# Four-stage image kernel: the first scan's B and C rows kept in fp32 and spread by one matmul each

## The diff under test

The B and C rows of the first scan stay fp32 in `bc_rows` (64 rows). One fp32 matmul over 64 rows spreads a state. The selector is fp32, 64 rows, and made by 16 copies out of the identity table, after the table `mid` has landed and after `diag_D`. The projections give 64 columns in place of 128. The second scan computes as before, with `split` and `left` of one row set.

```diff
-        split = sb("split", [P, 2, L], BF16)
-        rest = sb("rest", [P, 2, L], BF16)
-        left = sb("left", [P, 2, L])
-        c_sb = sb("c_sb", [P, L])
-        sel0 = sb("sel0", [P, NS, P], BF16)
+        split = sb("split", [P, L], BF16)
+        left = sb("left", [P, L])
+        bc_rows = sb("bc_rows", [64, 2, L])
+        sel0 = sb("sel0", [64, NS, P])
...
-            pool.wait_ge(loaded["early"], 16)
-            pool.tensor_tensor(sel0[:], W["pick16"].unsqueeze(2).to_broadcast([P, NS, P]),
-                               W["same_chunk"].unsqueeze(1).to_broadcast([P, NS, P]), ALU.mult).then_inc(const["sel0"], 1)
             pool.wait_ge(loaded["mid"], 16)
             pool.tensor_scalar(diag_D[0][:], W["ident"], W["l0_D"], None, ALU.mult).then_inc(const["diag0"], 1)
-            split_c_pool(pool)
+            for n in range(NS):
+                ins = pool.tensor_copy(sel0[:, n, :].rearrange("p (c d) -> p c d", c=CHUNKS),
+                                       W["ident"][0:64, n:64:NS].unsqueeze(2).to_broadcast([64, CHUNKS, DI]))
+            ins.then_inc(const["sel0"], 1)
             drive_pool(pool, 0)
...
-                w = W[("l0_wB", "l0_wC")[g]] if s == 0 else W["l2_wBC"]
-                pe.matmul(bank(MAMBA_BANK["parts"][g]), w, u[:], start=True, stop=True).then_inc(m["parts_ps"], 1)
+                w = W[("l0_wB", "l0_wC")[g]][:, 0:64] if s == 0 else W["l2_wBC"]
+                pe.matmul(bank(MAMBA_BANK["parts"][g], w.shape[1]), w, u[:], start=True, stop=True).then_inc(m["parts_ps"], 1)
...
             if s == 0:
-                pe.matmul(out, sel0[0:64, n, :], split[0:64, which, :], start=True, stop=False)
-                return pe.matmul(out, sel0[:, n, :], rest[:, which, :], start=False, stop=True)
-            return pe.matmul(out, sel2[:, which * NS + n, :], split[:, 0, :], start=True, stop=True)
+                return pe.matmul(out, sel0[:, n, :], bc_rows[:, which, :], start=True, stop=True)
+            return pe.matmul(out, sel2[:, which * NS + n, :], split[:], start=True, stop=True)
...
-                act.copy(c_sb[:], bank(MAMBA_BANK["parts"][1])).then_inc(m["c_copied"], 1)
-                act.copy(split[:, 1, :], bank(MAMBA_BANK["parts"][1])).then_inc(m["c_high"], 1)
+                act.copy(bc_rows[:, 1, :], bank(MAMBA_BANK["parts"][1], 64)).then_inc(m["c_rows"], 1)
...
-            dve.tensor_copy(split[:, 0, :], bank(MAMBA_BANK["parts"][0])).then_inc(m["high"], 1)
-            dve.wait_ge(m["high"], nth(s, "high", 1))
-            dve.tensor_tensor(left[:, 0, :], bank(MAMBA_BANK["parts"][0]), split[:, 0, :], ALU.subtract).then_inc(m["left"], 1)
-            dve.wait_ge(m["left"], nth(s, "left", 1))
             if s == 0:
-                dve.tensor_copy(rest[:, 0, :], left[:, 0, :]).then_inc(m["second"], 1)
-                dve.wait_ge(m["second"], nth(s, "second", 1))
-                dve.tensor_tensor(rest[0:64, 0, :], left[0:64, 0, :], rest[0:64, 0, :], ALU.subtract).then_inc(m["third"], 1)
-            else:
...
+                dve.tensor_copy(bc_rows[:, 0, :], parts[0:64]).then_inc(m["b_rows"], 1)
+                return
```

More of the change, by code:

```diff
@@ L193, in build @@
         xs_ready = {s: sems(f"xs{s}", ("low", "high")) for s in (0, 2)}
-        MB_COUNTS = {**{k: 1 for k in ("gates", "sz", "conv", "u", "dt_ps", "abs", "exp", "ln", "v", "w", "line", "rounded", "high",
-                                       "dt", "dtu", "alog", "expA", "negA", "y2", "left", "second", "third", "c_copied",
-                                       "c_high", "c_left", "c_second", "c_third")},
+        MB_COUNTS = {**{k: 1 for k in ("gates", "sz", "conv", "u", "dt_ps", "abs", "exp", "ln", "v", "w", "line", "rounded", "high", "b_rows",
+                                       "dt", "dtu", "alog", "expA", "negA", "y2", "left", "second", "third", "c_rows")},
                      "parts_ps": GROUPS[0],
@@ L267, in group_rsqrt_pool @@
             pool.tensor_tensor(gn_rs[:], gn_var[:], neg_half[:], ALU.pow).then_inc(n["rs"], 1)
[L269 to L278, removed]
         def drive_pool(pool, s):
@@ L422, in mamba_scan_pe @@
             pe.wait_ge(m["sz"], nth(s, "sz", 1))
-            pe.wait_ge(m["second"], nth(s, "second", 1))
-            pe.wait_ge(m["third"], nth(s, "third", 1))
+            if s == 0:
+                pe.wait_ge(m["b_rows"], 1)
+            else:
+                pe.wait_ge(m["second"], 1)
+                pe.wait_ge(m["third"], 1)
             spread_group(pe, s, 0, 1, B_BANK[1])
@@ L431, in mamba_scan_pe @@
                 combine_pe(pe)
-                pe.wait_ge(m["c_third"], 1)
+                pe.wait_ge(m["c_rows"], 1)
             spread_group(pe, s, 1, 0, C_BANK[0])
@@ L838, in split_dve @@
         def split_dve(dve, s):
-            m = MB
+            m, parts = MB, bank(MAMBA_BANK["parts"][0])
             dve.wait_ge(m["parts_ps"], nth(s, "parts_ps", 1))
-            dve.tensor_copy(split[:, 0, :], bank(MAMBA_BANK["parts"][0])).then_inc(m["high"], 1)
-            dve.wait_ge(m["high"], nth(s, "high", 1))
-            dve.tensor_tensor(left[:, 0, :], bank(MAMBA_BANK["parts"][0]), split[:, 0, :], ALU.subtract).then_inc(m["left"], 1)
-            dve.wait_ge(m["left"], nth(s, "left", 1))
             if s == 0:
-                dve.tensor_copy(rest[:, 0, :], left[:, 0, :]).then_inc(m["second"], 1)
-                dve.wait_ge(m["second"], nth(s, "second", 1))
-                dve.tensor_tensor(rest[0:64, 0, :], left[0:64, 0, :], rest[0:64, 0, :], ALU.subtract).then_inc(m["third"], 1)
-            else:
-                dve.tensor_copy(split[64:P, 0, :], left[64:P, 0, :]).then_inc(m["second"], 1)
-                dve.wait_ge(m["second"], nth(s, "second", 1))
-                dve.tensor_tensor(split[96:P, 0, :], left[96:P, 0, :], split[96:P, 0, :], ALU.subtract).then_inc(m["third"], 1)
+                dve.tensor_copy(bc_rows[:, 0, :], parts[0:64]).then_inc(m["b_rows"], 1)
+                return
+            dve.tensor_copy(split[:], parts).then_inc(m["high"], 1)
+            dve.wait_ge(m["high"], 1)
+            dve.tensor_tensor(left[:], parts, split[:], ALU.subtract).then_inc(m["left"], 1)
+            dve.wait_ge(m["left"], 1)
+            dve.tensor_copy(split[64:P, :], left[64:P, :]).then_inc(m["second"], 1)
+            dve.wait_ge(m["second"], 1)
+            dve.tensor_tensor(split[96:P, :], left[96:P, :], split[96:P, :], ALU.subtract).then_inc(m["third"], 1)
         def decay_rates_dve(dve, s):
```

## The computation

```python
xc = silu(conv(x @ W_in.T) + b_conv)          # 4 chunks x 32 rows, 256 steps
x_dbl = xc @ W_xproj.T
dt = softplus(x_dbl[..., :RK] @ W_dt.T + b_dt)
Bm = x_dbl[..., RK:RK + NS]                   # NS = 16 states
Cm = x_dbl[..., RK + NS:]
a  = exp(dt[..., None] * -exp(A_log))
bx = dt[..., None] * Bm[:, :, None, :] * xc[..., None]
h  = a_t * h + b_t                            # scan over the steps
y  = einsum('bdn,bn->bd', h, c_t)
```

## Baseline

| what | value |
|---|---|
| three timed executions, median (lowest to highest) | 171.22 us (169.54 to 174.33) |
| span of the profiled execution, slowest core (core 4) | 168.0 us (its own time is not given apart) |
| spans of the eight cores | 162.1 to 168.0 us |
| mean granted TensorE clock, core 4 / core 0 | 0.766 / 0.847 |
| TensorE busy, share of the span | 132.0 us, 79% |
| VectorE busy | 106.2 us, 63% |
| ScalarE busy | 75.5 us, 45% |
| GpSimd busy | 38.7 us, 23% |
| core 4, 20 to 49 us: TensorE busy, granted clock | 28.91 us, 0.52 |

### One profiled run, no edit

How to read it: one execution, slowest core, us unless ns; L and a number is a source line. 1 busy time by engine, 2 the same in 40 slices (tenths; PEclk the granted TensorE clock), 3 DMA queues, 4 the chain that set the end, 5 groups by cost and what they waited for, 6 DMA issues and landing times.

```text
span 168.0 us, 1666 instructions; the slowest of 8 cores (162.1 to 168.0 us)
## 1 busy us (share of the span) xinstructions
PE 132.0 (79%) x491; PEld 69.6 (41%) x491; DVE 106.2 (63%) x288; ACT 75.5 (45%) x174; POOL 38.7 (23%) x52
## 2 busy tenths in 40 slices
PE   6268699999999689889779749898998855396720
PEld 2013345433458243578222217734554433265410
DVE  2752627280990163079997999959933368999661
ACT  3015972009000375059999996132431099920000
POOL 1740081007999200500000820000000105600010
PEclk9857955555558956999855985559999999659995
DMA  5993000000000000000000000000000000000000
GB/s 134 248 291 85 0 0 0 4 0 0 0 0 2 0 0 0 2 4 0 0 0 0 0 0 2 0 0 2 4 2 0 0 0 0 2 4 0 0 0 16
DMA packets 762, 3.37 MB, mean 20 GB/s; under 512 B 112, under 2 KB 176, under 8 KB 624
## 3 DMA queue, kind: packets, MB, share of 16 engines
q1 hardware_dynamic: 752, 3.25, 7.1%
HBM read 3.19 MB, written 0.07 MB: 19 GB/s over the span
## 4 chain that ended last, share of the span: by engine, by line
PE 52%; DVE 18%; issue 14%; ACT 9%; POOL 2%; DVEq 2%; DMA 2%; POOLq 0%; ACTq 0%
PE psum L404 6%; PE psum L416 6%; PE psum L403 6%; PE psum L555 5%; PE psum L500 4%; PE psum L371 4%; DVE top L939 3%; DVE read_all L974 3%; PE psum L510 3%; PE psum L546 2%; PE psum L491 2%; DVE xhat L836 2%; ACT decay L682 2%; PE psum L486 2%; DMA table_first<-in_first 2%
## 5 line engine op out<-in xcount | busy, mean ns | idle before, releaser
L416 PE MATMUL psum<-read_all,table_mid 128*128 128x256 f32 x64 | 20.6, 477 | 6.2 <-DVE read_all L902 6.2
L371 PE MATMUL psum<-zeros 128*128 128x512 bf16 x57 | 20.3, 510 | 1.2 <-DVE zeros L1068 1.2
L895 DVE TENSOR_TENSOR_SCAN state_all<-decay,state_all 128x1024 f32<-128x1024 f32 x8 | 19.9, 2483 | 0.5 <-ACT decay L682 0.4
L416 PEld LDWEIGHTS psum<-read_all,table_mid 128*128 128x128 f32 x64 | 14.7, 243 | 9.6 <-DVE read_all L902 7.3
L728 ACT ACTIVATE above<-attn,neg_top 128x256 bf16<-128x256 f32 x42 | 18.6, 514 | 0.0
L510 PE MATMUL psum<-above,push 128*128 128x256 bf16 x42 | 12.8, 340 | 6.3 <-ACT above L728 5.2
L267 POOL TENSOR_TENSOR gn_rs<-gn_var,neg_half 64x1 f32<-64x1 f32 x4 | 2.2, 553 | 66.3 <-DVE gn_var L832 66.3
L939 DVE MAX8 top<-psum 128x8 f32<-128x256 f32 x42 | 15.2, 420 | 1.6 <-PE psum L510 1.4
L285 POOL TENSOR_TENSOR state_all<-dtu,b_copy 128x1024 f32<-128x1024 f32 x4 | 9.6, 2410 | 22.4 <-ACT b_copy L687 15.0
L403 PE MATMUL psum<-split,sel 64*128 64x256 bf16 x32 | 12.2, 381 | 1.4 <-DVE rest L849 1.4
L682 ACT ACTIVATE decay<-dt,negA 128x255 f32<-128x255 f32 x32 | 13.2, 497 | 0.0
(11 more groups left out here) (235 smaller groups left out, 222.3 us busy)
## 6 DMA issues: line engine op xcount, KB each, us to landing
table_late<-in_late SPq DMA_DIRECT2D x1, 1216.0 KB, 11.2
table_mid<-in_mid SPq DMA_DIRECT2D x1, 749.5 KB, 7.0
table_early<-in_early SPq DMA_DIRECT2D x1, 457.0 KB, 4.2
rows<-in_rows SPq DMA_DIRECT2D x1, 352.0 KB, 12.4
rows<-in_rows SPq DMA_DIRECT2D x1, 208.0 KB, 12.5
table_first<-in_first SPq DMA_DIRECT2D x1, 128.5 KB, 2.6
out<-out_sb SPq DMA_DIRECT2D x1, 64.0 KB, 2.0
```

Source lines behind the costliest of these rows:

```text
L371: pe.matmul(bank(k, P, 512), zeros[:, 0:P], zeros[:], start=True, stop=True)
L416: ins = pe.matmul(bank(MAMBA_BANK["y"]), W["ident"], read[g][:, j, :], start=False, stop=(g == NCH - 1 and j == PER - 1))
L895: dve.tensor_tensor_scan(flat, decay[g][:].rearrange("p j t -> p (j t)"), flat, 0.0, ALU.mult, ALU.add).then_inc(m["scanned"], 1)
```

## Timing with the edit

The kernel now needs 6.1% more time.

The changed kernel takes 181.94 us (median of four timed executions, 180.72 to 182.88) against 171.26 us before (169.54 to 174.33). The ratio is 1.061, 95% interval 1.049 to 1.073: 6% slower, where 5% faster was forecast.

The account below looks back on a forecast made before the run. TensorE was taken to bound the first scan, behind a chain through VectorE. Savings of 1.0 us (xhat), 1.3 us (split) and 6 us (matmuls) summed to 8.3 us less, 163 us, range 156 to 174.

Parts of the forecast that it names:

- I expect the fp32 stream to hold the full clock for most of the scan: First scan: 32 fp32 matmuls replacing bf16 pairs run mostly at full clock, saving 5 to 6 us, at most 7.
- the way to slower: First scan: matmuls over 64 rows leave the clock low, giving 175 us; chance of slower 0.17.
- the forecast's prices: First scan, low and full clock: bf16 pair 2 x 0.33 and 2 x 0.21 us, fp32 matmul 0.85 and 0.43 us.
- the slow case: First scan at low clock: 32 x 0.20 = 6.4 us more, less 2.3 us ahead, 175 us; slower had chance 0.17.
- the 2.3 us ahead of the scan: Ahead of the first scan: the saving set against the slow clock, with 1.0 us from xhat and 1.3 us from VectorE's split.
- The terms ahead of the scan: VectorE's chain before the first scan: xhat freed of the selector product, 1.0 us, and fewer split operations, 1.3 us less.
- VectorE's xhat held up by GpSimd's selector product: Ahead of the scan: without the product xhat ends over 3 us earlier, but ScalarE's wait leaves 1.0 us.
- three of four splitting operations gone: VectorE's split ahead of the scan, between 18.28 and 19.94 us, loses three of four operations: 1.3 us less.
- the gap that closes right ahead of the spread: Ahead of the scan: the gap after which the clock fell closes, supporting the full clock; no separate size given.

## Looking back

### Why the prediction was wrong

**The main cause.** The change replaced each pair of bf16 matmuls by one fp32 matmul over 64 of TensorE's 128 rows. In the profiled execution no core that was low after the first two passes of this stream rose while its matmuls ran (it did once behind fillers over 128 rows, between two stretches, and fell again). On the slowest core TensorE stayed at the low level from ahead of 14 us until it was in the closing sums of the states, after 58 us, and the 32 matmuls took 28.4 us, against 20.3 us for the pairs on the slowest core before. With the same matmuls over all 128 rows (data twice, zeros in the other half of the selector) every core was at the full level within the first eight matmuls, and the kernel took 162.09 us in place of 181.94, 5% less than the 171.7 us of the kernel before, run beside it. Widening only the projections left it at 181.11 us.

**The step that failed** was "I expect the fp32 stream to hold the full clock for most of the scan". It rested on a stretch before the change in which one core's clock rose just after four fp32 passes of the sums, and on the slowest core's rise in its closing fp32 sums. Both are matmuls over 128 rows; the new one has 64. The forecast named the 64 rows as the way to slower, with 175 us, and gave "slower" a chance of 0.17. No row that it used showed the clock rising under fp32 matmuls over 64 rows. Where the clock did come up, the forecast's prices held: with all 128 rows the 32 matmuls took 14.7 us on the slowest core, 5.6 us less than the pairs, where 5 to 6 us had been forecast. That this kernel also came near 163 us is in part luck, as its spread began at 21.27 us, later than the 20.09 us before, and the short matmuls and the sums at the full level made up for it.

**The sum of the slow case was also too small.** It was 6.4 us more for the matmuls less 2.3 us ahead, 175 us. On the slowest core y came 10.3 us later. The matmuls cost 8.1 us more: at the forecast's prices 32 of them take 27.2 us and took 28.4, and 32 pairs take 20.8 us and took 20.3, since the first of them ran at the full level. The sums cost 1.6 us more. And the 2.3 us ahead of the scan were not there: with the clock low the projections took nearly twice as long and the spread began at 20.38 us, not earlier than 20.09.

**The terms ahead of the scan were right as mechanisms.** The forecast had VectorE's xhat held up by GpSimd's selector product and three of four splitting operations gone. xhat fell from 3.84 to 0.40 us once no product ran beside it. On four of the eight cores, though, it had taken 0.40 us before too, as it began ahead of the product there, so this term was there for half of the cores. On the cores that ran the projections at the full level the spread began at 17.99 and 18.95 us, 1.1 to 2.1 us earlier than the 20.09 of the slowest core before; 2.3 us had been forecast. The Trainium skill, page "GPSIMD Engine Reference", section "1. Specifications", says that GpSimd shares its SBUF interfaces with VectorE, with contention for VectorE instructions in a two-port mode or with two inputs in SBUF. The 3.84 us for xhat beside the product, and the 1.19 us in place of 0.34 for the first part of xs beside the copies, agree that there is contention; which kind these instructions are, no run here shows.

**What was not seen** is that TensorE's unbroken work ahead of the scan was broken up. On the slowest core before, it ran from 9.78 to 14.8 us, the clock was full near 14.4, and the wait for xs, the input of the first projection, was 0.56 us; it was 0.24 us or less on the other seven, and all eight ran the last projection at the full level (1.03 us). After, the filler matmuls (on zeros, to keep TensorE busy) ended at 13.1 us on the slowest core, 1.1 us of waiting followed, on seven of the eight cores alike, and six cores ran the last projection at the low level (1.95 to 1.97 us). The forecast counted the gap that closes right ahead of the spread (1.42 us on the slowest core before, 0.17 us or none after), and not the one that opens ahead of the projections. With three more fillers the kernel took 171.76 us, 10 us less, and all cores were at the full level when the scan began. With the late selector in the kernel before, though, the time did not change (ratio 1.001, 0.993 to 1.009). A bf16 pair takes 0.65 us at the low level and an fp32 matmul 0.87 to 0.89, so a low core costs less there.

**The metric made it worse.** The forecast priced one core, the slowest before, with one level for the whole stream. In the profiled execution four of eight cores had spans of 157 to 160 us, as short as a kernel of 163 us or less needs. The slowest of eight counts, and the timed executions were at 180.7 to 182.9 us, each with a core at 178.9 us or more.

The Trainium skill, page "TensorE: Matmul & The Clock Gate", section "What's actually happening", says that throttled is the default and that activity releases it, by how busy the array was. Here TensorE was busy almost without a gap for 38 us at the low level, 28.4 us of them in matmuls over 64 rows, and with the same matmuls over 128 rows every core rose within the first eight. If "busy" is read as TensorE's busy time alone, the 64-row stream would have risen too, so for this kernel the measurement decides.

**What stays open** is why some cores fall at 27 to 28 us, shortly behind the short matmuls that stand between the first and second stretch of the spread, and others do not, and why four of the six low cores of the changed kernel came up at the head of the stream while two did not. In the kernel with three more fillers one of eight fell and with the selector product put back at its old place two; once down they stayed down until the closing sums over 128 rows. The run over 128 rows widened both the selector (with zeros) and the data (the same rows twice), so which of the two brings the clock up is not shown. Whether bf16 pairs over 128 rows each would also bring the clock back was not tried.

### What to carry to other kernels

Price a matmul at both clock levels, and ask of a new stream whether it can bring the clock up from low, not only whether it is as fast when up: here 64 rows could not and 128 rows with half of them zeros could, for 20 us. When a step ahead of a busy stretch gets shorter, look at what TensorE did in that time: here fillers that had left a wait of 0.24 us on most cores left 1.1 us, and three more of them gave 10 us back. And when the slowest of eight cores counts, forecast the worst core: a change can make half the cores faster and the kernel slower.

### What the runs showed that was not expected

- Rows in use, not busy time, went with the clock's return. Over 64 rows, 32 fp32 matmuls in 28.4 us brought no return on the slowest core; over 128 rows it came in the first eight matmuls, on eight cores of eight.
- The record of the granted clock can be wrong for most of a scan: 1.00 on core 6 with 10 passes in 4 us, as many as core 1 made at 0.50.
- A change between 64-row and 128-row matmuls goes with lost time: at the full level four fp32 passes of the sums take 1.06 us behind the 64-row fp32 spread and 0.86 us behind the same spread over 128 rows. At the low level they take 2.00 us behind it and 1.71 us behind the bf16 pairs of the kernel before, whose last matmul is over 128 rows.
- Which of two engines came first by hundredths of a microsecond decided over 3 us: where GpSimd's product began 0.06 us ahead of VectorE's xhat, xhat took 3.7 to 3.8 us (four cores), and where xhat began first, 0.40 us (four cores; on one it was 0.04 us ahead).
- Two cores with the same program and the same image took 157.3 and 178.9 us in one execution. The spread began at 20.81 and 20.38 us on them, and from there one ran at the full level and the other at the low one.
